# A graph network's attention layer: bias products padded to 128 rows, sums by source through a combined key and two load queues

**Trace summary.** One profiled execution on the slowest core, in us unless ns is written; L12 is line 12 of the kernel. 1 busy time (PEld: TensorE's weight loads), 2 busy tenths in 40 slices (PEclk: granted clock), 3 DMA queues, 4 the chain that ended last, 5 costly groups with the idle time before them and its releaser, 6 DMA issues. The chain is left out here.

```text
span 7102.7 us, 147656 instructions
## 1 busy us (share of the span) xinstructions
PE 5454.9 (77%) x38609; PEld 4092.5 (58%) x38609; DVE 5123.9 (72%) x18612; ACT 2137.1 (30%) x5581; POOL 4039.4 (57%) x4120
## 2 busy tenths in 40 slices
PE   3999998455555577777776398699999999999664
PEld 2777777244444445666664144476666666666553
DVE  4888888455555525777775698588888888888676
ACT  1000000200000001000000176377777777777100
POOL 1777776077777704777773000477777777777100
PEclk7999999666656666999998655799999999999898
DMA  1333333022222201222221100344444444444343
GB/s 52 88 87 89 86 89 78 13 63 64 63 63 63 62 1 45 66 66 66 66 66 31 54 1 1 91 131 131 130 129 131 129 130 130 129 131 126 108 139 91
DMA packets 355214, 582.57 MB, mean 82 GB/s; under 512 B 100443, under 2 KB 197144, under 8 KB 355042
## 3 DMA queue, kind: packets, MB, share of 16 engines
q0 software_dynamic: 183040, 362.91, 18.0%
q1 hardware_dynamic: 172130, 219.18, 10.8%
HBM read 510.18 MB, written 71.52 MB: 82 GB/s over the span
## 5 line engine op out<-in xcount | busy, mean ns | idle before, releaser
L556 POOL DMA_INDIRECT e_rows<-table_dram,e_idx x1632 | 1592.4, 976 | 546.1 <-issue 512.3
L1997 PE MATMUL bank<-x_w,x_hid 128*128 128x128 f32 x6528 | 953.4, 289 | 5.8 <-ACT x_hid L2046 5.8
L769 POOL DMA_INDIRECT e_rows<-table_dram,e_idx x816 | 814.8, 999 | 248.4 <-issue 246.9
L1946 POOL DMA_INDIRECT message_rows_dram<-x_row,x_pidx x816 | 803.1, 984 | 266.3 <-issue 245.9
L1938 POOL DMA_INDIRECT x_y<-flow_table_dram,x_idx x816 | 784.3, 961 | 270.1 <-issue 198.9
L1997 PEld LDWEIGHTS bank<-x_w,x_hid 128*128 128x128 f32 x6528 | 797.0, 192 | 104.6 <-ACT x_hid L2046 6.2
L812 PE MATMUL bank<-e_rows,e_hot 128*128 128x160 f32 x1632 | 440.0, 440 | 504.5 <-DMA e_rows<-table_dram,e_idx 254.7
L626 PE MATMUL bank<-e_hot,e_prod_v 128*96 128x96 f32 x4896 | 782.5, 269 | 0.0
L621 PE MATMUL bank<-e_hot,e_prod_s 128*128 128x128 f32 x3264 | 712.5, 301 | 72.3 <-DVE l_acc_x L689 47.2
L576 ACT ACTIVATE e_hid<-bank 128x256 f32<-128x256 f32 x408 | 156.8, 384 | 1930.4 <-PE bank L599 1920.6
L668 DVE TENSOR_TENSOR e_prod_s<-bank,e_rows 128x128 f32<-128x128 f32 x1632 | 461.5, 283 | 354.9 <-DMA e_rows<-table_dram,e_idx 354.2
(11 more groups left out here) (381 smaller groups left out, 10118.7 us busy)
## 6 DMA issues: line engine op xcount, KB each, us to landing
a_row<-message_rows_dram SPq DMA_DIRECT2D x204, 264.0 KB, 2.7
x_ea<-in_attr64T SPq DMA_DIRECT2D x408, 128.0 KB
x_scaled<-attn_rows_dram SPq DMA_DIRECT2D x408, 128.0 KB
e_rows<-table_dram,e_idx POOLq DMA_INDIRECT x2448, 2.5
e_attr<-in_attr64T SPq DMA_DIRECT2D x408, 64.0 KB
x_y<-flow_table_dram,x_idx POOLq DMA_INDIRECT x816
message_rows_dram<-x_row,x_pidx POOLq DMA_INDIRECT x816
e_attr<-in_attr8T SPq DMA_DIRECT2D x408, 8.0 KB
```

The costliest lines, as they stand in the source:

```text
L556: nc.gpsimd.indirect_dma_start(rows[:, k.h4, j, :], None, t.table, bass.IndirectOffsetOnAxis(ap=idx[:, k.h4, j:j + 1], axis=0)).then_inc(r ...
L769: nc.gpsimd.indirect_dma_start(rows[:, k.h4, j, :], None, t.table, bass.IndirectOffsetOnAxis(ap=idx[:, k.h4, j:j + 1], axis=0)).then_inc(r ...
L1946: nc.gpsimd.indirect_dma_start(a.rows, bass.IndirectOffsetOnAxis(ap=pidx[:, k.h2, j:j + 1], axis=0), row[:, k.h2, j, :], None).then_inc(se ...
L1997: nc.tensor.matmul(o[:, s * O:(s + 1) * O], hid[:, s, c, e], w2[:, s, c, :], start=(j % 2 == 0 and s == 0 and c == 0), stop=False, skip_gr ...
```

**Starting point.**

| stage (us from the start) | length | busy in it | TensorE clock granted |
|---|---|---|---|
| profiled execution 7104.4, its span 7102.7 | | TensorE 5454.9, VectorE 5123.9, ScalarE 2137.1, GpSimd 4039.4 | 0.856 |
| `logits`, 4053 to 4400 | 347 us | TensorE 330.36, VectorE 302.79, ScalarE 253.61, GpSimd 0 | 0.50 |
| `messages`, 4500 to 6600 | 2100 us | TensorE 2054.58, VectorE 1713.68, ScalarE 1489.81, GpSimd 1573.33 | 0.99 |
| `flow_sums`, 6630 to 7010 | 380 us | TensorE 249.28, VectorE 288.10, ScalarE 0, GpSimd 0 | 0.90 |

**Computes.**

```python
row, col = (edge_index[0], edge_index[1])
n = xn.shape[0]
concat = jnp.concatenate([xn[col], xn[row]], axis=-1)
logits = jax.nn.leaky_relu(concat @ w_att + b_att, SLOPE)
flow_in = jnp.concatenate([xn[col], edge_attr], axis=-1)

def direction(mask, w1, b1, g1, be1, w2, b2, g2, be2):
    attn = _masked_softmax(logits, mask[:, None])
    h = attn * flow_in
    h = _block(h, w1, b1, g1, be1)      # relu(layernorm(h @ w1 + b1) * g1 + be1)
    h = _block(h, w2, b2, g2, be2)
    h = jnp.where(mask[:, None], h, 0.0)
    return jax.ops.segment_sum(h, row, num_segments=n)
flow_d2t = direction(row < col, ...)
flow_t2d = direction(row > col, ...)
```

**Modification.**

- `edge_masks` writes one key per edge in place of the bare source number: the source plus 0, 8192 or 16384, by which of the two masks holds.
- `logits`: the source row is no longer spread by TensorE; a DMA broadcasts it from DRAM to 128 partitions as bf16, four buffers deep, and VectorE compares it there.
- `messages`: masks, ones and the split bias tables get 128 partitions, of which all but the first 6 or 3 hold zero.
- `flow_sums`: the load of a group is split into two halves by partition, one issued by SyncE and one by ScalarE; ScalarE computes the key relative to the window; one comparison on VectorE with a table of 128 values, run two groups ahead, gives both masked one-hots; keys and one-hots have four buffers.

Cut to the core (a semaphore that counts loads, the sizes of the row tiles and the number of `s_split` are left out):

```diff
@@ -1503,9 +1504,14 @@
                 link(nc.vector.tensor_copy(f[:, :, s], both[:, s, :]))
             link(nc.vector.tensor_copy(a.high[:], ints[:]))
             link(nc.vector.memset(a.meta[:], 0.0))
-            link(nc.vector.tensor_copy(a.meta[:, :, 0], f[:, :, 0]))
             link(tt(a.meta[:, :, 1], f[:, :, 0], f[:, :, 1], ALU.is_lt))
             link(tt(a.meta[:, :, 2], f[:, :, 0], f[:, :, 1], ALU.is_gt))
+            stt = nc.vector.scalar_tensor_tensor
+            link(stt(out=a.meta[:, :, 0], in0=a.meta[:, :, 1], scalar=-2.0 * KEY, in1=f[:, :, 0], op0=ALU.mult,
+                     op1=ALU.add))
+            link(stt(out=a.meta[:, :, 0], in0=a.meta[:, :, 2], scalar=-1.0 * KEY, in1=a.meta[:, :, 0], op0=ALU.mult,
+                     op1=ALU.add))
+            link(ts(a.meta[:, :, 0], a.meta[:, :, 0], 2.0 * KEY, None, ALU.add))
 
             link(ts(idxf[:], a.meta[:, :, 2], float(NP), None, ALU.mult))
             link(tt(idxf[:], idxf[:], f[:, :, 1], ALU.add))
...
@@ -1547,8 +1555,11 @@
                 k = at(0)
 
                 sp.wait_ge(S["spread"], k.back4)
-                for s in range(2):
-                    sp.dma_start(row[:, k.h4, s, :], a.low_rows[s:s + 1, k.span(GE)]).then_inc(row_in[k.h4], 16)
+                sp.wait_ge(S["hot_src"], k.back4)
+                sp.sem_inc(S["loads"], 1)
+                sp.dma_start(row[:, k.h4, :], a.low_rows[1:2, k.span(GE)]).then_inc(row_in[k.h4], 16)
+                sp.dma_start(wide[:, k.h4, :], a.low_rows[0:1, k.span(GE)].broadcast_to([P, GE])).then_inc(
+                    wide_in[k.h4], 16)
 
             run(sp, step)
 
...
@@ -1559,13 +1570,10 @@
             pe.wait_ge(s_ones, 1)
 
             def spread_rows(k):
-                pe.wait_ge(row_in[k.h4], k.landed(2))
-                pe.wait_ge(S["hot_src"], k.back2)
+                pe.wait_ge(row_in[k.h4], k.landed(1))
                 pe.wait_ge(S["distance"], k.back2)
-                for s in range(2):
-                    last = nc.tensor.matmul(spread[k.h2][s][:, :], ones[:], row[:, k.h4, s, :], start=True,
-                                            stop=True)
-                last.then_inc(S["spread"], 1)
+                nc.tensor.matmul(spread[k.h2][:, :], ones[:], row[:, k.h4, :], start=True, stop=True).then_inc(
+                    S["spread"], 1)
 
             def pick_parts(k):
                 pe.wait_ge(S["hot_src"], k.done)
...
@@ -1623,10 +1631,10 @@
                 dve.sem_inc(S[n], CREDIT)
 
             def low_hots(k):
-                dve.wait_ge(S["spread"], k.done)
+                dve.wait_ge(wide_in[k.h4], k.landed(1))
 
                 dve.wait_ge(S["picked"], k.back2)
-                nc.vector.tensor_scalar(hot[:, k.h2, 0, :], spread[k.h2][0][:, :], a.iotaP[:, 0:1], None,
+                nc.vector.tensor_scalar(hot[:, k.h2, 0, :], wide[:, k.h4, :], a.iotaP[:, 0:1], None,
                                         ALU.is_equal).then_inc(S["hot_src"], 1)
 
...
@@ -1837,12 +1845,12 @@
         raw = sb("raw", [2, 512])
         raw2 = sb("raw2", [1, 256])
         split, split2 = sb("split", [2, 3, 512], BF16), sb("split2", [1, 3, 256], BF16)
-        vecs, vecs2 = sb("vecs", [6, 512], BF16), sb("vecs2", [3, 256], BF16)
-        ones = sb("ones", [3, P], BF16)
+        vecs, vecs2 = sb("vecs", [P, 512], BF16), sb("vecs2", [P, 256], BF16)
+        ones = sb("ones", [P, P], BF16)
         eps = sb("eps", [P, 1])
         idx, pidx = sb("idx", [P, 4, TG], I32), sb("pidx", [P, 2, TG], I32)
         ea, scaled = sb("ea", [P, 4, GE]), sb("scaled", [P, 4, GE])
-        mask = sb("mask", [6, 4, GE], BF16)
+        mask = sb("mask", [P, 4, GE], BF16)
         y = sb("y", [P, 4, TG, H])
         z = sb("z", [P, 2, TG, H])
...
@@ -1882,7 +1890,11 @@
             def _(dve):
                 link = linker(dve, s_c)
                 dve.wait_ge(s_raw, 16 * len(raws))
-                link(nc.vector.memset(ones[:], 1.0))
+                link(nc.vector.memset(ones[:], 0.0))
+                link(nc.vector.memset(ones[0:3, :], 1.0))
+                nc.vector.memset(mask[:], 0.0)
+                nc.vector.memset(vecs[:], 0.0)
+                nc.vector.memset(vecs2[:], 0.0).then_inc(s_split, 1)
                 link(nc.vector.memset(eps[:], EPS))
                 for r, sp_ in ((raw, split), (raw2, split2)):
                     for q in range(3):
...
@@ -2230,16 +2241,16 @@
                 with eng.Fori(0, count) as p:
                     run(eng, step, ahead, behind, base=eng.snap(p * IT))
 
+            rows = a.rows[0:EP].rearrange("(g p j) c -> g p (j c)", p=P, j=TG)
+
             @block.sync
             def _(sp):
-                rows = a.rows.rearrange("(g p j) c -> g p (j c)", p=P, j=TG)
-
                 def step(at):
                     k = at(0)
 
                     sp.wait_ge(S["sums"], k.back4)
-                    sp.dma_start(row[:, k.h4, :, :].rearrange("p j c -> p (j c)"),
-                                 rows[k.span(1)].rearrange("a p f -> (a p) f")).then_inc(in_[k.h4], 16)
+                    sp.dma_start(row[0:64, k.h4, :, :].rearrange("p j c -> p (j c)"),
+                                 rows[k.span(1), 0:64].rearrange("a p f -> (a p) f")).then_inc(in_[k.h4], 16)
 
                 passes(sp, step)
 
@@ -2250,11 +2261,11 @@
                 def step(at):
                     k = at(0)
                     pe.wait_ge(S["hot"], k.done)
-                    pe.wait_ge(in_[k.h4], k.landed(1))
+                    pe.wait_ge(in_[k.h4], k.landed(2))
                     pe.wait_ge(S["added"], k.back2)
                     for j in range(TG):
                         last = nc.tensor.matmul(o[k.h2][:, 0:2 * AWIN], row[:, k.h4, j, 0:H],
-                                                hot[:, k.h2, j, :, :].rearrange("p s w -> p (s w)"),
+                                                hot[:, k.h4, j, :],
                                                 start=j == 0, stop=j == TG - 1)
                     last.then_inc(S["sums"], 1)
 
@@ -2264,38 +2275,48 @@
             def _(pool):
                 nc.gpsimd.memset(acc[:, 1, :], 0.0).then_inc(s_init, 1)
 
+            @block.scalar
+            def _(act):
+                act.sem_inc(S["rel"], CREDIT)
+
+                def load(k):
+                    act.wait_ge(S["sums"], k.back4)
+                    act.dma_start(row[64:P, k.h4, :, :].rearrange("p j c -> p (j c)"),
+                                  rows[k.span(1), 64:P].rearrange("a p f -> (a p) f")).then_inc(in_[k.h4], 16)
+
+                def relative(k):
+                    act.wait_ge(in_[k.h4], k.landed(2))
+
+                    act.wait_ge(S["hot"], k.back4)
+                    nc.scalar.activation(rel[:, k.h4, :], row[:, k.h4, :, H], ACT.Identity,
+                                         bias=a.baseB[:, k.span(1)], scale=-1.0).then_inc(S["rel"], 1)
+
+                def step(at):
+                    if at(0):
+                        relative(at(0))
+                    if at(3):
+                        load(at(3))
+
+                passes(act, step, ahead=3)
+
             @block.vector
             def _(dve):
                 nc.vector.memset(acc[:, 0, :], 0.0).then_inc(s_init, 1)
-                nc.vector.tensor_copy(iota[:], a.iota[:, 0:AWIN]).then_inc(s_win, 1)
+                nc.vector.tensor_scalar(iota[:, 0:AWIN], a.iota[:, 0:AWIN], -1.0, None, ALU.mult).then_inc(s_win, 1)
+                nc.vector.tensor_scalar(iota[:, AWIN:2 * AWIN], a.iota[:, 0:AWIN], -1.0, -1.0 * KEY, ALU.mult,
+                                        ALU.add).then_inc(s_win, 1)
                 nc.vector.tensor_copy(win[:], a.win0[:]).then_inc(s_win, 1)
-                dve.wait_ge(s_win, 2)
+                dve.wait_ge(s_win, 3)
                 dve.wait_ge(s_init, 2)
-                for n in ("rel", "eq", "hot", "added"):
+                for n in ("hot", "added"):
                     dve.sem_inc(S[n], CREDIT)
 
-                def relative(k):
-                    dve.wait_ge(in_[k.h4], k.landed(1))
-
-                    dve.wait_ge(S["eq"], k.back2)
-                    nc.vector.tensor_scalar(rel[:, k.h2, :], row[:, k.h4, :, H], a.baseB[:, k.span(1)], None,
-                                            ALU.subtract).then_inc(S["rel"], 1)
-
-                def compare(k):
+                def one_hots(k):
                     dve.wait_ge(S["rel"], k.done)
-                    dve.wait_ge(S["hot"], k.back2)
-                    nc.vector.tensor_tensor(eq[:, k.h2], iota[:].unsqueeze(1).broadcast_to([P, TG, AWIN]),
-                                            rel[:, k.h2, :].unsqueeze(2).broadcast_to([P, TG, AWIN]),
-                                            ALU.is_equal).then_inc(S["eq"], 1)
-
-                def one_hots(k):
-
-                    dve.wait_ge(S["eq"], k.done)
-                    dve.wait_ge(S["sums"], k.back2)
-                    nc.vector.tensor_tensor(
```

(40 more changed lines are left out.)

**Estimate beforehand.** A ring of ScalarE, VectorE and TensorE was taken to bound the sums by source at about 2.8 us a group. 7120.7 + 170 (sums) - 55 (logits) - 10 (messages) + 4 (preparation) = 7230 us, range 7110 to 7330.

**Effect.** The edit cost 6.1% of the run time.

The changed kernel took 7562.2 us (median of four runs, 7536.32 to 7574.18) against 7124.28 us before (four runs as well): a ratio of 1.061, 95% interval 1.058 to 1.064. The profiled execution had a span of 7534.6 us, 431.9 us more than the one before.

What follows compares the result with a forecast made beforehand.

Steps and rivals of the forecast that it cites:

- The ring: Sums by source: waits among ScalarE, VectorE and TensorE close a circle, so one group cannot overlap the next; about +170 us.
- The length of a turn: Sums by source: one group around the circle of waits takes about 2.8 us, costing 204 x 0.85, about +170 us.
- the products: Sums by source: TensorE's part of each turn, 1.28 us; the loss grows if TensorE gets a lower clock.
- the issue of a load: Sums by source: ScalarE's time to issue the load of group k+4, 0.33 us of each turn.
- the hand-overs: Sums by source: semaphores between engines, given no figure of their own; less small overlaps, a turn is about 2.8 us.
- The logits: Logits stage: ScalarE is left as bound at about 1.45 us a group against 1.80 before; -55 us.
- The messages: Messages stage: GpSimd's indirect transfers fill the 2,100 us, so TensorE's gain from padding goes unused; about -10 us.
- The other side: Sums by source: ScalarE's issue runs ahead, about 1.35 us a group, 120 us less, near 6935 us; faster by over 0.2%: 0.18.

**Why the prediction was right in its mechanism and wrong in its size.**

The main cause: in the sums by source the change tied ScalarE, VectorE and TensorE into a ring that lets one group pass per turn, and the turn took 4.33 us where a group had taken 1.94. ScalarE issues a load that must wait for the sums of group k before it computes the key of k+2; VectorE compares k+2 before it adds the sums of k-1; TensorE needs that addition for k+1. Turning only VectorE's two operations around brought the changed kernel from 7562.2 to 7082.8 us.

- **The ring, right.** That one group cannot overlap the next was forecast from the order of the waits alone. In the changed kernel's trace issue, key, comparison, addition and products follow one another with hardly any overlap, and the comparison waited 696 us for the key while the key waited 590 us for TensorE. Opening it at the other link, with both half loads issued by SyncE, gave 7111.7 us.
- **The length of a turn, wrong: about 2.8 us was predicted, 4.33 measured.** This step failed, and with it the sum (+170 us predicted for the stage, +483 measured). The prediction added up five operations and let small overlaps stand against the semaphores; in one turn of the changed kernel's trace, 4.26 us from issue to issue, the operations are 3.85 and the hand-overs between engines 0.41. Three terms were too small.

  First, the products were put at 1.28 us, with the remark that a lower clock would cost more; the granted clock fell from 0.90 to 0.50, and they took 2.08 us, the largest part of the miss. With four idle products more per group the clock was 1.00, the products took 1.16 us, the turn 3.44, and the kernel 7347.7 us: the clock alone cost 0.89 us a turn, about 180 us of the stage (0.89 x 203). In the changed kernel TensorE stood idle for 2.2 us of each turn and was granted 0.50 from 6590 us to its last product; with the idle products it stood idle for about 1.3 us of each and was granted 1.00. The Trainium skill says in "TensorE: Matmul & The Clock Gate", section "Part 1: The HAM clock gate", that the throttled state is the default and that activity releases it; these two runs agree. The stage of the logits does not fit it so simply: before the change TensorE was busy there for 330 of 347 us and was granted 0.50 all the same.

  Second, the issue of a load was taken as 0.33 us from SyncE's load of 128 partitions before; ScalarE's load of 64 takes 0.50, and the key 0.30 in place of 0.22.

  Third, the hand-overs were counted as nothing beside small overlaps: from the end of the products to the issue 0.18 us, from the issue to the key 0.23, from the key to the comparison 0.03 and from the addition to the products 0.05, against one overlap of 0.08 (comparison and addition). Each is far below an operation, but a ring pays all of them in every turn.
- **The logits, right in the bound, the number in part by luck: -55 us predicted, -59.0 measured.** ScalarE was forecast as the bound at about 1.45 us a group; it is busy 255 of 280 us there, and 1.44 us pass per group (280 over 194). But the forecast set this against 1.80 us before, from a stretch of 347 us that began 15 us ahead of the first pick; from first to last pick it was 1.74 (352.2 over 203). By its own rates, 0.35 us over 204 groups, the gain would have been 71 us; it took 55 without a reason.
- **The messages, right: -10 us predicted, -16.6 measured.** It was forecast that GpSimd's indirect transfers fill this stage and leave TensorE's gain unused. From 5000 to 5200 us GpSimd was busy 152.2 us before and 152.5 after, while TensorE's busy time fell from 197.3 to 154.8 us. Over the whole stage GpSimd's idle time ahead of its transfers fell from 536 to 520 us, which is about what the stage gained. The padding did its work on TensorE, and it bought next to nothing. What it did shows at the weight loads of the masked bias, before and after (mean ns, then idle time before them):

```profile
L1986 PEld LDWEIGHTS bank<-x_vecs,x_mask 6*128 6x128 bf16 x816 | 74.2, 91 | 274.6 <-issue 274.6
```

```profile
L1998 PEld LDWEIGHTS bank<-x_vecs,x_mask 128*128 128x128 bf16 x816 | 80.2, 98 | 21.3
```

  A load of 6 rows between products of 128 rows stood 0.34 us (274.6 over 816) in which nothing visible held it; a load of 128 rows is 7 ns longer and waits 0.03. From one such bias product to the next, with the 128-row products between them, 0.84 us passed before (loads at 5203.72 and 5204.56 us) and 0.55 after (5209.53 and 5210.08); in the second block, with 3 rows, it was 1.30 and 1.00. Eight of them a group at 0.3 us make about 2.4 us, and TensorE's busy time fell by 2.2 us a group (42.5 us over 19.6 groups). The Trainium skill, "TensorEngine Tiling (Array Packing)", section "Key Properties", says that a change of tiling mode drains the engine; these figures agree with that, though the trace does not name the mode of a load and no run here padded the operands alone.
- **The other side did not come.** The strongest rival to the forecast was that ScalarE's issue runs ahead, so that the ring stays open and a group takes about 1.35 us. In the trace the key stands behind the issue in ScalarE's program order, and the issue behind the sums. Even with the ring open in the two ways tried, the new sums took 2.16 and 2.27 us a group, against 1.94 before. VectorE's work fell, but longer rings took its place: with VectorE's two operations turned around, two groups shared a turn of 4.11 us; with both half loads issued by SyncE, the key waited 365 us for loads that land after 2.6 us. The lower clock, 0.80 and 0.76 against 0.90, may have a part in it that no run separates. With the sums and the key of before and the rest as changed the kernel took 7041.3 us, 1.1% below the kernel before.

**What to carry to other kernels.**

Before work is moved to an engine that also issues transfers, write down what each instruction stands behind in its own engine's order, follow the waits until they come back to the start, and divide the length of that ring, hand-overs included, by the number of groups it spans; an engine's busy time says nothing about it. In a ring a freed engine is a cost of its own: TensorE's lower clock lengthens the turn that made it idle (2.08 us of products at 0.50, 1.16 at 1.00), so a product has to be costed at either level of the clock. And an engine that is made faster gains next to nothing beside the one that sets the pace: in the messages TensorE's busy time fell by a fifth beside GpSimd, and the stage by 16.6 of 2097 us.

**What the runs showed of the hardware that was not expected.**

Half a load takes longer to issue than the whole. SyncE's load of 128 partitions, 264 KB, was issued in 333 ns in the kernel before; its half, 64 partitions, took 469 ns, on ScalarE's queue 500 ns, and the landing went from 2.7 to 2.9 us (2.6 with both halves issued by SyncE). Why is not shown; the halves are also addressed in another way. The Trainium skill advises in "DMA: Bandwidth & Descriptors", section "Rules for kernel authors", against two transfers to disjoint halves of the partitions, since both go over the same engines; nothing in these runs speaks for the split, though none loads whole groups in the new sums.

Work that nobody needs made the kernel faster: four products more per group took 215 us off the changed kernel, 180 of them in the traced stage, since they kept TensorE at 1.00 of its clock in a stage where it had been granted 0.50.
